# Query and key operand rows stored with the two heads of a pair side by side

**Trace summary.** How to read it: one execution, slowest core, us unless ns; L and a number is a source line. 1 busy time by engine, 2 the same in 40 slices (tenths; PEclk the granted TensorE clock), 3 DMA queues, 4 the chain that set the end, 5 groups by cost and what they waited for, 6 DMA issues and landing times.

```text
span 608.1 us, 10870 instructions
## 1 busy us (share of the span) xinstructions
PE 495.4 (81%) x3333; PEld 316.3 (52%) x3333; DVE 388.9 (64%) x980; ACT 346.0 (57%) x675; POOL 258.5 (43%) x372
## 2 busy tenths in 40 slices
PE   3453858989889889999998799889997998975864
PEld 1311534667555457555555477555655765543553
DVE  2541635665648584687577666865785668656996
ACT  3531735756657575666567667655766666534620
POOL 2801424534536453345465444354564345674000
PEclk9855887989979899999899899997998999977985
DMA  7689989999999899999999999999999999910002
GB/s 214 171 277 339 330 261 362 360 343 349 341 363 369 313 366 365 370 369 360 360 373 365 362 360 360 363 359 349 342 366 364 373 368 387 384 54 1 1 0 69
DMA packets 88844, 185.18 MB, mean 305 GB/s; under 512 B 9276, under 2 KB 38460, under 8 KB 88444
## 3 DMA queue, kind: packets, MB, share of 16 engines
q1 hardware_dynamic: 87172, 183.02, 85.3%
q10 hardware_dynamic: 1520, 1.22, 0.7%
q0 software_dynamic: 96, 0.26, 0.2%
HBM read 90.09 MB, written 94.37 MB: 303 GB/s over the span
## 4 chain that ended last, share of the span: by engine, by line
DMA 35%; PE 32%; DVE 10%; SPq 8%; ACT 6%; issue 5%; POOL 3%; ACTq 0%; DVEq 0%; POOLq 0%
DMA windows<-work 26%; PE bank L1449 7%; PE bank L1385 6%; PE bank L1461 6%; PE bank L1439 3%; DMA qv_parts<-qkv_st 3%; PE bank L1505 2%; DMA qv_st<-qv_parts 2%; ACT work L764 2%; DMA work<-l_rows 2%; SPq L390 2%; DVE arena L343 2%; DVE work L1023 1%; PE bank L1417 1%; POOL work L596 1%
## 5 line engine op out<-in xcount | busy, mean ns | idle before, releaser
L596 POOL TENSOR_SCALAR work<-work,s_max 128x512 f32<-128x512 f32 x256 | 184.6, 722 | 258.2 <-DVE s_max L1043 257.4
L778 ACT ACTIVATE arena<-bank 128x512 f32<-128x512 f32 x256 | 152.7, 607 | 74.7 <-PE bank L1449 73.9
L764 ACT ACTIVATE work<-bank 128x512 f32<-128x512 f32 x192 | 115.1, 601 | 117.4 <-PE bank L1385 66.0
L1449 PE MATMUL bank<-small,work 128*128 128x128 f32 x1024 | 160.7, 281 | 8.5 <-POOL work L596 5.3
L1385 PE MATMUL bank<-rp_st,qv_st 72*128 72x128 bf16 (+2 forms) x768 | 125.5, 272 | 45.5 <-ACT work L764 15.0
L1449 PEld LDWEIGHTS bank<-small,work 128*128 128x128 f32 x1024 | 131.0, 145 | 57.5 <-issue 25.3
L1043 DVE CUSTOM_DVE_ANT_0 work<-bank,arena 128x512 f32<-128x512 f32 x172 | 117.4, 685 | 65.1 <-PE bank L1439 64.9
L1023 DVE COPY work<-bank 128x512 f32<-128x512 f32 x128 | 88.2, 689 | 66.4 <-PE bank L1385 37.7
L1385 PEld LDWEIGHTS bank<-rp_st,qv_st 72*128 72x128 bf16 x768 | 62.5, 105 | 116.9 <-issue 59.9
L1439 PE MATMUL bank<-k_st,qu_st 72*128 72x512 bf16 x256 | 101.3, 396 | 1.8 <-DMA k_st<-k_parts 1.0
L1043 DVE CUSTOM_DVE_ANT_0 work<-bank,w_nat 128x512 f32<-128x512 f32 x84 | 57.5, 686 | 33.2 <-PE bank L1439 33.1
(11 more groups left out here) (190 smaller groups left out, 468.2 us busy)
## 6 DMA issues: line engine op xcount, KB each, us to landing
windows<-work SPq DMA_DIRECT2D x128, 640.0 KB, 8.7
arena<-windows SPq DMA_DIRECT2D x86, 512.0 KB, 7.6
w_nat<-windows SPq DMA_DIRECT2D x42, 512.0 KB, 7.8
qv_st<-qv_parts SPq DMA_DIRECT2D x96, 48.0 KB
qu_st<-qu_parts SPq DMA_DIRECT2D x96, 48.0 KB
k_st<-k_parts SPq DMA_DIRECT2D x96, 48.0 KB
l_rows<-qkv_st SPq DMA_DIRECT2D x3, 768.0 KB, 10.4
work<-l_rows SPq DMA_DIRECT2D x1, 2304.0 KB, 10.5
```

The source lines that it names most:

```text
L596: pool.tensor_scalar(s_sb[:, U % 4, :], s_sb[:, U % 4, :], -1.0, s_max[:, U % 8:U % 8 + 1], ALU.mult, ALU.add).then_inc(S["shifted"], 1)
L764: act.activation(raw_spot(g), raw_bank(g), ACT.Copy).then_inc(S["raw_act"], 1)
L778: act.activation(probT[:, n % 2, :, i * P:(i + 1) * P], B(2 + U % 2).rearrange("p (c q) -> p c q", c=TPB), ACT.Exp, scale=SCALE).then_inc( ...
L1449: ins = pe.transpose(B(2 + U % 2)[:, c * P:(c + 1) * P], s_sb[:, U % 4, c * P:(c + 1) * P], ident)
```

**Old kernel.**

| | before |
|---|---|
| median of 3 runs | 610.52 us (609.83 to 613.67) |
| profiled execution, its own time | 609.87 us |
| span of that execution | 608.1 us |
| TensorE busy | 495.4 us (81%) |
| VectorE, ScalarE, GpSimd busy | 388.9, 346.0, 258.5 us |
| mean granted TensorE clock | 0.899 of full speed |
| DMA packets | 88844, of which 38460 under 2 KB |
| DMA bytes | 185.18 MB, mean 305 GB/s |

**Reference program.**

```python
xn = _layernorm(x)                                   # (4, 512, 128)
q, k, v = (heads(xn @ W.T) for W in (Wq, Wk, Wv))    # (4, 16, 512, 8)
rp = (r @ Wr.T).reshape(2 * Lq - 1, H, d_head).transpose(1, 0, 2)
AC = einsum('bhid,bhjd->bhij', q + u_bias, k)
BD = _rel_shift(einsum('bhid,hjd->bhij', q + v_bias, rp))
attn = softmax((AC + BD) * scale)
out = einsum('bhij,bhjd->bhid', attn, v)
x = x + out * silu(ffn(xn))          # then a second layer of attention and experts
```

**Modification.** The three DRAM tensors get the order (batch, head pair, slot, dimension, head of the pair, position). A row of one dimension then holds both heads' 512 positions, 2 KB on end, and each load of a group has 24 rows of 2 KB on both sides. For the stores to stay whole, the rows of the transposed q and k are put in the order (pair, dimension, head) where the weights are transposed, and the two bias columns are loaded in that order, by four DMAs in place of two. The store of a part writes 8 pairs of 16 rows where it wrote 16 heads of 8 rows. The zeros behind the columns of q + v_bias stand once behind both heads. The values of the matmuls are the same.

```diff
@@ -96,9 +96,9 @@
             return ctx.enter_context(nc.semaphore(name))
 
 
-        qv_parts = nc.dram_tensor("qv_parts", (NB, H, SPLITS, DH, L), BF16, kind="Internal").ap()
-        qu_parts = nc.dram_tensor("qu_parts", (NB, H, SPLITS, DH, L), BF16, kind="Internal").ap()
-        k_parts = nc.dram_tensor("k_parts", (NB, H, SLOTS, DH, L), BF16, kind="Internal").ap()
+        qv_parts = nc.dram_tensor("qv_parts", (NB, H // GROUP, SPLITS, DH, GROUP, L), BF16, kind="Internal").ap()
+        qu_parts = nc.dram_tensor("qu_parts", (NB, H // GROUP, SPLITS, DH, GROUP, L), BF16, kind="Internal").ap()
+        k_parts = nc.dram_tensor("k_parts", (NB, H // GROUP, SLOTS, DH, GROUP, L), BF16, kind="Internal").ap()
         rp_parts = nc.dram_tensor("rp_parts", (SLOTS, DH, H, 2 * L), BF16, kind="Internal").ap()
         l1_rows = nc.dram_tensor("l1_rows", (P, T - TPB, 3 * D), F32, kind="Internal").ap()
         windows = nc.dram_tensor("windows", (AHEAD, P, RAWC), F32, kind="Internal").ap()
@@ -131,7 +131,7 @@
 
         rp_st = sb("rp_st", [P, H, 2 * L], BF16)
         qu_st = sb("qu_st", [P, 2, GROUP, L], BF16)
-        qv_st = sb("qv_st", [P, 2, GROUP, L + 2], BF16)
+        qv_st = sb("qv_st", [P, 2, GROUP * L + 2], BF16)
         k_st = sb("k_st", [P, 2, GROUP, L], BF16)
         v_ext = sb("v_ext", [P, 2, TPB, H, VS])
         s_max = sb("s_max", [P, 8])
@@ -387,7 +387,7 @@
                 sp.wait_ge(S["part3"], m + 1)
                 rows = (qv_parts, qu_parts, k_parts)[kind][b]
                 for s in range(SLOTS if kind == 2 else SPLITS):
-                    sp.dma_start(rows[:, s], parts_room(m)[:, s % SPLITS, :]).then_inc(parts_out[m], 16)
+                    sp.dma_start(rows[:, s].rearrange("g d h n -> g (d h) n"), parts_room(m)[:, s % SPLITS, :]).then_inc(parts_out[m], 16)
 
             def load_qv(g):
 
@@ -398,8 +398,8 @@
                     sp.wait_ge(S["raw_done"], CHUNKS * GROUP * (g - 1))
                 for r in range(SPLITS):
                     rows = slice(r * SPLITS * DH, (r + 1) * SPLITS * DH)
-                    sp.dma_start(qv_st[rows, g % 2, :, 0:L],
-                                 qv_parts[b, h:h + GROUP].rearrange("h s d n -> (s d) h n")).then_inc(ld_qv[g % 2], 16)
+                    sp.dma_start(qv_st[rows, g % 2, 0:GROUP * L],
+                                 qv_parts[b, h // GROUP].rearrange("s d h n -> (s d) (h n)")).then_inc(ld_qv[g % 2], 16)
 
             def load_quk(g):
 
@@ -411,10 +411,10 @@
                     sp.wait_ge(S["scored"], TPB * GROUP * (g - 1))
                 for r in range(SPLITS):
                     rows = slice(r * SPLITS * DH, (r + 1) * SPLITS * DH)
-                    sp.dma_start(qu_st[rows, g % 2],
-                                 qu_parts[b, h:h + GROUP].rearrange("h s d n -> (s d) h n")).then_inc(ld_quk[g % 2], 16)
-                    sp.dma_start(k_st[rows, g % 2],
-                                 k_parts[b, h:h + GROUP, r:r + SPLITS].rearrange("h s d n -> (s d) h n")).then_inc(ld_quk[g % 2], 16)
+                    sp.dma_start(qu_st[rows, g % 2].rearrange("a h n -> a (h n)"),
+                                 qu_parts[b, h // GROUP].rearrange("s d h n -> (s d) (h n)")).then_inc(ld_quk[g % 2], 16)
+                    sp.dma_start(k_st[rows, g % 2].rearrange("a h n -> a (h n)"),
+                                 k_parts[b, h // GROUP, r:r + SPLITS].rearrange("s d h n -> (s d) (h n)")).then_inc(ld_quk[g % 2], 16)
 
             def store_half(n, half):
 
@@ -520,7 +520,7 @@
         def _(pool):
             pool.memset(eps_col[:, :], EPS).then_inc(S["init"], 1)
             pool.memset(b_row[:, 3 * D:QKVR], 0.0).then_inc(S["init"], 1)
-            pool.memset(qv_st[:, :, :, L:], 0.0).then_inc(S["init"], 1)
+            pool.memset(qv_st[:, :, GROUP * L:], 0.0).then_inc(S["init"], 1)
             pool.dma_start(b_row[:, 0:3 * D], bqkv.partition_broadcast(P)).then_inc(in_b1, 16)
             pool.dma_start(b_row[:, QKVR:], bproj.partition_broadcast(P)).then_inc(in_b1, 16)
             order = [0]
@@ -669,8 +669,10 @@
         def _(act):
             act.dma_start(small[:, :], c_small).then_inc(in_small, 16)
             act.dma_start(place, c_place).then_inc(in_place, 16)
-            act.dma_start(vb_col[:, :], v_bias.rearrange("h (d o) -> (h d) o", o=1)).then_inc(in_bias, 16)
-            act.dma_start(ub_col[:, :], u_bias.rearrange("h (d o) -> (h d) o", o=1)).then_inc(in_bias, 16)
+            for h in range(GROUP):
+                act.dma_start(vb_col[h:P:GROUP, :], v_bias[h:H:GROUP].rearrange("g (d o) -> g d o", o=1)).then_inc(in_bias, 16)
+            for h in range(GROUP):
+                act.dma_start(ub_col[h:P:GROUP, :], u_bias[h:H:GROUP].rearrange("g (d o) -> g d o", o=1)).then_inc(in_bias, 16)
 
             def deviations_0(lo, hi):
 
@@ -724,7 +726,7 @@
             for k in range(2):
                 act.wait_ge(S["rp_rest"], k + 1)
                 act.activation(rp_split[:, 1, k * L:(k + 1) * L], rp[:, k * L:(k + 1) * L], ACT.Copy).then_inc(S["rp_mid"], 1)
-            act.wait_ge(in_bias, 32)
+            act.wait_ge(in_bias, 32 * GROUP)
             part1(0, B(2))
             part1(1, B(2))
             part2(0)
@@ -985,7 +987,7 @@
                 dve.tensor_tensor(parts_room(m)[:, 2, :], rest_room(m), parts_room(m)[:, 1, :], ALU.subtract)\
                     .then_inc(S["part3"], 1)
 
-            dve.wait_ge(in_bias, 32)
+            dve.wait_ge(in_bias, 32 * GROUP)
             rest(0, B(2))
             rest(1, B(2))
             part3(0)
@@ -1323,7 +1325,10 @@
             pe.wait_ge(in_wr, 16)
             pe.wait_ge(in_w0, 48)
             for j in range(4):
-                ins = pe.transpose(B(0)[:, j * P:(j + 1) * P], w_nat[:, j - 1, :] if j else wr_nat, ident)
+                dst = B(0)[:, j * P:(j + 1) * P]
+                if j - 1 in (WQ, WK):
+                    dst = dst.rearrange("p (g d h) -> p g h d", h=GROUP, d=DH)
+                ins = pe.transpose(dst, w_nat[:, j - 1, :] if j else wr_nat, ident)
             ins.then_inc(S["turned_a"], 1)
             pe.wait_ge(in_place, 16)
             pe.wait_ge(S["evac_a"], 1)
@@ -1382,7 +1387,7 @@
                 if g >= 2:
                     after_raw_out(pe, g - 2)
                 for at, width, q, e in PIECES[c]:
-                    ins = pe.matmul(raw_bank(g)[:, at:at + width], qv_st[0:ROWS, slot, n % GROUP, q:q + P], rp_st[0:ROWS, h, e:e + width],
+                    ins = pe.matmul(raw_bank(g)[:, at:at + width], qv_st[0:ROWS, slot, n % GROUP * L + q:n % GROUP * L + q + P], rp_st[0:ROWS, h, e:e + width],
                                     start=True, stop=True)
                 ins.then_inc(S["raw_done"], 1)
```

**Estimate beforehand.** The prediction took DMA throughput to bound the steady stage, with TensorE close behind. It summed 610.5 us, less 4 for merged rows, plus 8 for part stores, to about 615 us, range 603.5 to 623.

**Effect.** Change in run time: +0.92%.

| | before | after |
|---|---|---|
| median of 20 runs each | 609.75 us (606.44 to 613.67) | 615.10 us (611.13 to 624.19) |
| ratio, 95% interval | 1 | 1.0092 (1.0070 to 1.0114) |
| profiled span | 608.1 us | 611.5 us |
| DMA packets, of them under 2 KB | 88844, 38460 | 81580, 24284 |

What follows compares the result with a forecast made beforehand.

Steps and rivals of the forecast that it cites:

- DMA throughput bounds the steady stage, and DMA time moves the end nearly one for one: From 250 to 300 us sixteen DMA engines are always busy at 367 GB/s; DMA time added or removed moves the end.
- Merged rows save 4 us: In the 288 loads of 48 KB, 6,912 fewer rows, about 9 ns saved each, 4 us over sixteen engines.
- The stores cost 8 us, of 15.7 if nothing hides them: 44 part stores with 8 outermost load eight engines, 0.36 us more per store, 15.7 us; about 8 us after hiding.
- The sum: Whole kernel: 610.5 us, less 4 for merged rows, plus 8 for the part stores, about 615 us.
- SyncE's share stays: On SyncE's queue: it issues as many DMAs as before, so its share is unchanged.
- Bias loads and permuted transposes are small: At the start: the bias loads and permuted weight transposes are early and small; no time was added for them.
- The slow side: Nothing hides the halved stores, loaded engines hold back every window store: 622 us; slower by over 1% had chance 0.40.

**Why the prediction was right, and where its terms were off.**

**The main cause.** The changed kernel takes 615.10 us where the kernel before takes 609.75 (ratio 1.0092, 1.0070 to 1.0114) because its part stores run on eight of the sixteen DMA engines. Each of the 44 stores of 128 KB has 8 head pairs outermost on the DRAM side where it had 16 heads. In a kernel that does nothing but move data, stores of these two forms ran at 339 GB/s with a mean engine share of 1.07, and at 191 GB/s with 0.54. The changed kernel has 352 fewer packets under 512 B that are not rows, eight for each store; in the kernel of bare DMAs the number of such packets, 3488, is that of the engines used by each DMA, added up. Keeping the merged loads and giving the stores 16 outermost again (with the weight order and bias loads of the kernel before) took 605.29 us (0.9939 of before, 0.9905 to 0.9974), so the stores cost about 9.3 us and the merged loads gain about 3.7. A second pair of kernels differs only in a gap in DRAM that leaves 8 outermost: 601.14 us without it, 618.15 us with it.

The Trainium skill has this as a rule, in "DMA: Bandwidth & Descriptors", in the section "Why a DMA increments its semaphore by 16 and not by 1": a DMA is dealt to the largest number of engines, at most 16, that divides the slowest dimension of both access patterns. By that rule the trace agrees for all three forms run bare: 16 against 128 at a share of 1.07, 8 against 128 at 0.54, 24 against 24 at 0.76 and 0.74, where the rule gives sixteen, eight and twelve. That the eight are the lowest-numbered, as the page also says, no run here shows.

**DMA throughput bounds the steady stage, and DMA time moves the end nearly one for one.** The first half fits: from 235 to 500 us the DMA share is 1.01 before and 1.02 after. It is not shown by itself, since TensorE is busy 244 and 246 of these 265 us. The second half held for the merged rows, which gained about what they were priced at, and not for the stores, of whose price some 4 us did not reach the end.

**Merged rows save 4 us.** The total held, its derivation did not. With stores of 16 outermost, the kernel takes 605.29 us with merged rows and 610.99 with the same rows apart, 0.8% or 5 us, give or take 3; the kernel before against 605.29 gives 3.7 us. The prediction took 9 ns for each merged row from two stretches with mixed traffic, and spread the rows over sixteen engines, while a load of 24 rows is dealt to twelve. Bare loads moved 202 GB/s with 1 KB rows and 209 with 2 KB. If the twelve engines are counted as full, that is 61 ns for 1 KB (1,024 x 12 / 202) and 118 for 2 KB, 4 ns saved per merged row; by their measured shares, 0.76 and 0.74 of sixteen, it is 62 and 116 ns, and 7 ns saved. The 576 of 6,912 merged rows that fall to each engine then save 2.4 to 4 us, an estimate. The loads are also issued a little faster: those of q + v_bias take a median of 0.392 us to issue in the 605.29 us kernel against 0.422 in the kernel before. When in the run the gain comes is not settled: in the stage without part stores, two kernels with rows apart took 262.6 and 261.5 us, and four with merged rows 257.6, 259.1, 260.0 and 262.4.

**The stores cost 8 us, of 15.7 if nothing hides them.** The mechanism was right and the size a little low: about 9.3 us, give or take 2.5. An engine among the eight moves 191 / 8 = 24 GB/s, where among sixteen it moved 339 / 16 = 21; why, was not tried. So the full price is 0.30 us per store (0.69 less 0.39), 13.2 us for 44, and about 4 us of it do not reach the end. It is paid while parts are stored: when the last of them have been stored, the changed kernel is 6.3 us behind the kernel with the same loads and stores of 16 outermost, of 7.8 us at the end. Part of it goes through TensorE's clock: its mean over the run was granted at 0.886 of full speed (the median of the runs) against 0.899 with stores of 16 outermost, and the same 3,333 matmuls were busy for 500.2 us against 495.4. One such place is near 180 us, where a batch's last store of k parts takes 8.8 us from issue to landing in place of 5.7 and TensorE stands idle for 6.9 us in place of 5.1. The granted clock is then 0.50, the lower of its two levels (1.2 GHz), from 185 to 190 us and 0.78 from 190 to 195, where the other kernel has 0.66 from 180 to 185 and 1.00 after it. What the clock is of the 9.3 us was not separated.

**The sum.** That 615 was met within 1 us has some luck in it. The 8 us were half of 15.7 without a reading for the half, the saving came out right from a price per row that was too high and from too many engines, and the start of the sum, 610.5, was 0.8 us above the median of twenty runs.

**SyncE's share stays.** This step missed, in a small way: its queue went from 8% to 10% of the chain of waits, though it issues as many DMAs to load and store parts. It goes with the narrow stores: with the same merged loads and 16 outermost it had 7%, in the second pair 9% without the gap and 12% with it. Whether it waits behind the slower stores, or the chain takes another path, was not tried.

**Bias loads and permuted transposes are small.** This held for the like of them. A kernel with permuted weight transposes and reordered bias columns, in another order, took 601.14 us and was the fastest of all. The four bias loads of the change itself were not run alone.

**The slow side.** It was priced at 622 us, with the full 15.7 us of the stores and nothing hidden. The median stayed 7 us below: the bare stores give a full price of 13.2 us and not 15.7, and 9.3 of it reached the end.

**What to carry to other kernels.**

When a layout in DRAM is changed to make one side's rows longer, look at the outermost count of the other side's pattern too: here 16 became 8, half of the DMA engines had no part in 44 stores, and the 4 us won by longer rows turned into a loss of 5. A layout that keeps both was at hand: with the slot and dimension outside of the head, loads have 24 merged rows of 2 KB and stores keep 16 heads outermost, at 605.29 us; with the rows made in the order (dimension, head), the stores are contiguous, 601.14 us. That the narrow stores hold back the full-width DMAs behind them is not shown: from 60 to 235 us a window store took a median of 8.7 us to land in the changed kernel, 8.5 in the kernel before and 8.4 with merged loads and stores of 16 outermost.

**What the runs showed of the hardware.**

- A bare store of 128 KB takes 0.39 us with 16 outermost and 0.69 us with 8; the share of sixteen engines falls from 1.07 to 0.54, while each engine used gets a little faster (21 to 24 GB/s).
- The count of packets under 512 B tells how many engines a DMA uses: the kernel of bare DMAs has 3488, which is 48 x 16 + 48 x 8 + 192 x 12 + 2 x 16, and both pairs of whole kernels with 44 stores on sixteen and on eight engines differ by 352.
- Bare loads of 24 partitions reach 202 GB/s with rows of 1 KB and 209 with rows of 2 KB, at mean shares of 0.76 and 0.74.
- The issue time on SyncE depends on the form of the pattern: 0.45 us for a store of 128 rows on end, 0.57 with 8 outermost, 0.60 with 16 times 8 rows; 0.38 us for a load of 24 rows of 2 KB, and 0.77 us when its 48 rows of 1 KB lie at one even pitch. A kernel with 288 of these last loads took 666.61 us, 1.0955 / 1.0092 = 1.086 of the changed kernel, from which it differs in these loads and in the gaps between rows in DRAM, with no byte more; why such a load is slow to issue is open.
